# A GNN and mixture-of-experts layer on one core: x rebuilt instead of read again, four routing parts instead of five, gates, scatters and closing placed elsewhere

### What is the reference?

```python
# N = 6250 rows, D = 256, 106250 edges sorted by dst, 16 experts, top 2, F = 512, all float32
xn = layernorm(x)
agg = segment_sum(xn[src] * edge_weight[:, None], dst)                  # graph part
q, k, v = split(xn @ Wqkv.T, 3); k, v = inst_norm(k), inst_norm(v)      # 8 heads of 64
attn = (q @ (k.T @ v)) / N                                             # linear attention over all rows
x2 = x + agg @ gnn_w + attn @ Wout.T + bout
y = layernorm(x2)
logits = y @ gate_w + gate_b; top 2 experts, softmax over the two
moe = sum over the two of w_e * (relu(y @ w1[e] + b1[e]) @ w2[e] + b2[e])
z = y + moe
out = x2 + layernorm(z) * gamma + beta
```

### Which lines change?

- `mix` no longer reads x again from DRAM. X2 holds the normalized row; VectorE multiplies it by the kept standard deviation (`std0`) and adds the bias, and the mean goes in with the products, in the two instructions that were there before.
- The parts are (0, 16, 30, 42, 49) instead of (0, 14, 26, 35, 42, 49). With `NPOS`, that makes 47 + 43 + 39 + 29 = 158 positions of experts instead of 43 + 39 + 33 + 29 + 29 = 173.
- `plan()` is written anew: a group's gate is put at least 8 us (by its own clock) after its mix, `rank` and `slots` 4 and 8 us after the part's last gate, and the scatter two batches after `slots` instead of three; the time allowed in a slot has 6 us of lag instead of 3.
- Closing goes by two tiles instead of up to four. One buffer of its own (`fin_room`) lets some closings stand beside the gathers, with their picks put into GpSimd's queue a batch ahead of the gathers' end of use; six buffers in the ring serve the rest.
- `accs` is one buffer instead of two; a skipped position is told from `etab` itself, and `taken` is gone.

```diff
--- before.py
+++ after.py
@@ -47,7 +47,7 @@
 W2BROW = W2ROW + D
 
 
-PT = (0, 14, 26, 35, 42, NT)
+PT = (0, 16, 30, 42, NT)
 NPART = len(PT) - 1
 MOST = max(b - a for a, b in zip(PT, PT[1:]))
 ROWS_OF = [min(N, PT[p + 1] * P) - PT[p] * P for p in range(NPART)]
@@ -60,12 +60,11 @@
 XROWS = [max(NPOS[i::2]) * TS + 2 * P for i in range(2)]
 DUMMY = NPOS[-1] * TS
 WB = 3
-XA = 6
 XB = 4
 MG = 2
 GROUPS = [(a + i, min(a + i + MG, b)) for a, b in zip(PT, PT[1:]) for i in range(0, b - a, MG)]
-FG = 4
-FB = 3
+FG = 2
+EB, TB = 1, 6
 FIN = [(a + i, min(a + i + FG, b)) for a, b in zip(PT, PT[1:]) for i in range(0, b - a, FG)]
 FIN_OF = [[f for f in range(len(FIN)) if PART[FIN[f][0]] == p] for p in range(NPART)]
 SLACK = 6
@@ -83,8 +82,9 @@
 
 
 
-GATHER, EDGES_PE, KV_PE, MID_PE, MIX_PE, GATE_PE, TAKEN_PE, LEFT_PE = 1.254, 2.1, 5.0, 11.0, 2.1, 1.0, 3.75, 1.5
-LAG = 3.0
+GATHER, SCATTER = 1.254, 1.28
+EDGES_PE, KV_PE, MID_PE, MIX_PE, GATE_PE, TAKEN_PE, LEFT_PE = 2.4, 5.0, 11.0, 2.2, 1.0, 3.9, 1.6
+LAG, BEHIND = 6.0, 8.0
 
 
 def plan():
@@ -92,33 +92,43 @@
 
     slots = [[] for _ in range(NB + 1)]
     pool = [[] for _ in range(NB + 1)]
-    kvs = list(range(NT))
-    mixes, gates, routes = list(range(len(GROUPS))), [], []
-    tiles, ready = [], {}
-    landed, now = 0.0, 0.0
-    todo, begun_fins = list(range(len(FIN))), []
-
-    def emit(work, b, part_ready):
-
-        if routes:
-            what, p = routes.pop(0)
+    kvs, mixes, gates, routes = list(range(NT)), list(range(len(GROUPS))), [], []
+    tiles, ready, mixed_at, over = [], {}, {}, {}
+    fins, opened = list(range(len(FIN))), []
+    now, landed = 0.0, 0.0
+
+    def pool_time(b):
+        n = sum(2 * (PT[w[1] + 1] - PT[w[1]]) if w[0] == "scatter" else 2 * (FIN[w[1]][1] - FIN[w[1]][0]) for w in pool[b])
+        return SCATTER * n
+
+    def gate_due(b, hurry):
+        if not gates:
+            return False
+        return hurry or now >= mixed_at[gates[0]] + BEHIND
+
+    def one(work, b, hurry):
+
+        if routes and (hurry or now >= routes[0][2]):
+            what, p, _ = routes.pop(0)
             work.append((what, p))
             if what == "slots":
-                ready[p] = b + 4
-                pool[min(b + 3, NB)].append(("scatter", p))
+                at = min(b + 2 - (not tiles), NB)
+                ready[p] = at + 1
+                pool[at].append(("scatter", p))
                 tiles.extend((p, j) for j in range(NPOS[p]))
             return 0.5
-        if len(gates) > 1 or gates and not (mixes and complete(GROUPS[mixes[0]][1] - 1) <= b):
+        if gate_due(b, hurry):
             g = gates.pop(0)
             work.append(("gate", g))
             if GROUPS[g][1] in PT:
                 p = PART[GROUPS[g][0]]
-                routes.extend([("rank", p), ("slots", p)])
+                routes.extend([("rank", p, now + 4.0), ("slots", p, now + 8.0)])
             return GATE_PE * (GROUPS[g][1] - GROUPS[g][0])
-        if mixes and complete(GROUPS[mixes[0]][1] - 1) <= b:
+        if mixes and complete(GROUPS[mixes[0]][1] - 1) <= b and len(gates) < 3:
             g = mixes.pop(0)
             gates.append(g)
             work.append(("mix", g))
+            mixed_at[g] = now + MIX_PE
             return MIX_PE * (GROUPS[g][1] - GROUPS[g][0])
         return 0.0
 
@@ -127,48 +137,71 @@
             return 0.0
         p, j = tiles.pop(0)
         work.append(("moe", p, j))
+        if j == NPOS[p] - 1:
+            over[p] = b
         return TAKEN_PE if j < SURE[p] + 9 else LEFT_PE
+
+    free_from = [0] * EB
     for b in range(NB):
         landed += GATHER * BT
         now = max(now, landed) + EDGES_PE
-        until = landed + GATHER * (BT + sum(2 * (PT[w[1] + 1] - PT[w[1]]) for w in pool[b])) + LAG
+        until = landed + GATHER * BT + pool_time(b) + LAG
+        work = slots[b]
+        for f, at in opened:
+            if at == b:
+                work.append(("fin1", f))
+        if fins and PART[FIN[fins[0]][0]] in over and over[PART[FIN[fins[0]][0]]] < b and b + 5 < NB:
+            buffer = len(opened) % EB
+            if free_from[buffer] <= b + 1:
+                f = fins.pop(0)
+                pool[b + 1].append(("pick", f))
+                opened.append((f, b + 3))
+                free_from[buffer] = b + 5
         while now < until:
             before = now
             if kvs:
-                slots[b].append(("kv", kvs.pop(0)))
+                work.append(("kv", kvs.pop(0)))
                 now += KV_PE
                 if not kvs:
                     slots[b + 1].append(("mid", 0))
                 continue
             if ("mid", 0) in slots[b + 1]:
                 break
-            if slots[b] == [("mid", 0)]:
+            if work == [("mid", 0)]:
                 now += MID_PE
-            now += emit(slots[b], b, ready)
-            now += expert(slots[b], b)
+            now += one(work, b, False)
+            now += expert(work, b)
+            if now == before:
+                now += one(work, b, True)
             if now == before:
                 break
-        landed += GATHER * sum(2 * (PT[w[1] + 1] - PT[w[1]]) for w in pool[b])
-    tail = slots[NB]
-    while mixes or gates or routes:
-        emit(tail, NB - 1 if False else NB, ready)
-        if len(tiles) and ready[tiles[0][0]] < NB + 3:
-            expert(tail, NB + 3)
-
-    def next_fin():
-        if begun_fins:
-            tail.append(("fin2", begun_fins.pop()))
-        if todo and (PART[FIN[todo[0]][0]] < (tiles[0][0] if tiles else NPART)):
-            begun_fins.append(todo[0])
-            tail.append(("fin1", todo.pop(0)))
-    while tiles:
-        next_fin()
-        for _ in range(3):
-            expert(tail, NB + 4)
-    while todo or begun_fins:
-        next_fin()
-    picks = [("pick", w[1]) for w in tail if w[0] == "fin1"]
-    pool[NB] = [w for w in pool[NB] if w[1] < NPART - 1] + picks[:2] + [("scatter", NPART - 1)] + picks[2:]
+        work += [("fin2", f) for f, at in opened if at == b]
+        landed += pool_time(b)
+    tail, end, last = slots[NB], pool[NB], NPART - 1
+    assert not end
+    rows_at, waiting, closing = None, [], []
+    while mixes or gates or routes or tiles or fins or waiting or closing:
+        before = now
+        if mixes or gates or routes:
+            now += one(tail, NB, not tiles)
+            if end and end[-1] == ("scatter", last):
+                landed = max(landed, now) + 2 * SCATTER * (NT - PT[last])
+                rows_at, ready[last] = landed + 4.0, 0
+        if tiles and (tiles[0][0] < last or rows_at is not None and now >= rows_at):
+            now += expert(tail, NB + 9)
+        if closing:
+            tail.append(("fin2", closing.pop()))
+        elif waiting and waiting[0][1] <= now:
+            closing.append(waiting[0][0])
+            tail.append(("fin1", waiting.pop(0)[0]))
+        while fins and len(waiting) < 4 and PART[FIN[fins[0]][0]] in over and (rows_at is not None or len(waiting) < 2):
+            f = fins.pop(0)
+            end.append(("pick", f))
+            landed = max(landed, now + (4.0 if PART[FIN[f][0]] == last else 0.0)) + 2 * SCATTER * (FIN[f][1] - FIN[f][0])
+            waiting.append((f, landed + 3.0))
+        if now == before:
+            now += 1.0
+        assert now < 5000.0
     return slots, pool
 
 
@@ -177,6 +210,7 @@
 MIXES = [w[1] for w in ORDER if w[0] == "mix"]
 GATES = [w[1] for w in ORDER if w[0] == "gate"]
 FINS = [w[1] for w in ORDER if w[0] == "fin1"]
+EARLY_FINS = sum(w[0] == "fin1" for b in range(NB) for w in SLOTS[b])
 MIX_AT = {q: n for n, q in enumerate(q for g in MIXES for q in range(*GROUPS[g]))}
 GATE_AT = {q: n for n, q in enumerate(q for g in GATES for q in range(*GROUPS[g]))}
 _AT = {w[:2]: n for n, w in enumerate(ORDER)}
@@ -202,7 +236,8 @@
 
 def fin_buffer(f):
 
-    return FINS.index(f) % FB
+    n = FINS.index(f)
+    return n % EB if n < EARLY_FINS else EB + (n - EARLY_FINS) % TB
 
 
 def fin_before(f):
@@ -241,7 +276,7 @@
         ring = sb("ring", [P, 2 * BT, D])
         S = [sb(f"S{i}", [P, BT, W]) for i in range(2)]
         Pm = [sb(f"Pm{i}", [P, P]) for i in range(2)]
-        accs = [sb(f"accs{i}", [P, D]) for i in range(2)]
+        accs = sb("accs", [P, D])
         tT = [sb(f"tT{i}", [P, D]) for i in range(2)]
         gnn_sb = sb("gnn_sb", [P, KD, D])
         M = sb("M", [P, KD, D])
@@ -284,6 +319,7 @@
         cmp_t = take(max(NPOS), E)
         yo = [take(D) for _ in range(2)]
 
+        fin_room = sb("fin_room", [P, EB * 2 * FG, D])
         dstrel = sb("dstrel", [P, ET])
         ew = sb("ew", [P, ET])
         src_sb = sb("src_sb", [P, ET], I32)
@@ -305,6 +341,7 @@
         bn = sb("bn", [P, CH, 6])
         mv = sb("mv", [P, NT, 2])
         rstd = sb("rstd", [P, NT])
+        std0 = sb("std0", [P, NT])
         nmr = sb("nmr", [P, NT])
         f_bn = sb("f_bn", [P, FG, 6])
         f_mv = sb("f_mv", [P, FG, 2])
@@ -317,7 +354,6 @@
         prob = sb("prob", [P, 2, NT])
```

(58 more changed lines are left out.)

### What does the profiler show before the change?

One profiled execution on the slowest core, in us unless ns is written; L12 is line 12 of the kernel. 1 busy time (PEld: TensorE's weight loads), 2 busy tenths in 40 slices (PEclk: granted clock), 3 DMA queues, 4 the chain that ended last, 5 costly groups with the idle time before them and its releaser, 6 DMA issues. The chain is left out here.

```text
span 1689.8 us, 25340 instructions
## 1 busy us (share of the span) xinstructions
PE 1207.4 (71%) x7570; PEld 939.6 (56%) x7570; DVE 595.5 (35%) x1834; ACT 471.2 (28%) x1288; POOL 1004.9 (59%) x1090
## 2 busy tenths in 40 slices
PE   0299999977652798895439887849787697737770
PEld 0155555545531677784228776738676586636660
DVE  7355554534341022224202223222232122554444
ACT  4044343322210233332113332313233232312220
POOL 3577777776367776664677655776567333444233
PEclk9999999997765899997669999879898898978895
DMA  9495333333234767985357777777797777678883
GB/s 337 138 315 169 106 104 105 107 114 105 63 116 148 231 214 265 311 314 164 123 193 228 272 276 270 270 241 237 243 328 272 266 249 244 231 246 267 318 311 105
DMA packets 173617, 363.98 MB, mean 215 GB/s; under 512 B 27968, under 2 KB 109248, under 8 KB 173344
## 3 DMA queue, kind: packets, MB, share of 16 engines
q1 hardware_dynamic: 80896, 186.89, 31.6%
q0 software_dynamic: 49296, 134.68, 25.8%
q10 hardware_dynamic: 43280, 40.65, 7.2%
HBM read 302.20 MB, written 59.90 MB: 214 GB/s over the span
## 5 line engine op out<-in xcount | busy, mean ns | idle before, releaser
L641 POOL DMA_INDIRECT ring<-normed_rows,src_sb x831 | 796.0, 958 | 456.8 <-issue 283.3
L1264 PE MATMUL ps<-room 128*128 128x128 f32 x2368 | 317.0, 291 | 28.3 <-DMA room<-in_w1b 19.6
L1277 PE MATMUL ps<-room 128*128 128x256 f32 x1184 | 292.8, 392 | 44.8 <-issue 41.0
L1264 PEld LDWEIGHTS ps<-room 128*128 128x128 f32 x2368 | 303.7, 208 | 33.8 <-issue 23.2
L1277 PEld LDWEIGHTS ps<-room 128*128 128x128 f32 x1184 | 221.4, 197 | 72.9 <-issue 44.2
L1075 DVE TENSOR_TENSOR desk<-ps,room 128x256 f32<-128x256 f32 x173 | 72.8, 422 | 525.0 <-PE ps L1277 495.2
L754 ACT ACTIVATE room<-ps,room 128x128 f32<-128x128 f32 x592 | 169.2, 369 | 196.3 <-PE ps L1264 193.7
L1140 PE MATMUL ps<-ring,S 128*32 128x256 f32 x1680 | 121.4, 428 | 134.9 <-issue 110.3
L632 POOL DMA_INDIRECT ring<-results_by_slot,slot_i x98 | 96.9, 989 | 152.0 <-DMA result<-ring 76.9
L1167 PE MATMUL ps<-room,tT 128*128 128x512 f32 x392 | 179.2, 600 | 0.1
L1157 PE MATMUL ps<-ident,X 128*128 128x128 f32 x294 | 75.2, 346 | 117.4 <-ACT X L715 92.9
(11 more groups left out here) (146 smaller groups left out, 1182.0 us busy)
## 6 DMA issues: line engine op xcount, KB each, us to landing
room<-in_w2b SPq DMA_DIRECT2D x119, 640.0 KB, 6.6
room<-in_w1b SPq DMA_DIRECT2D x119, 514.0 KB, 5.6
room<-rows_by_slot SPq DMA_DIRECT2D x173, 128.0 KB
results_by_slot<-desk ACTq DMA_DIRECT2D x173, 128.0 KB
ring<-normed_rows,src_sb POOLq DMA_INDIRECT x831
normed_rows<-X SPq DMA_DIRECT2D x7, 896.0 KB, 7.9
X<-in_x ACTq DMA_DIRECT2D x49, 128.0 KB, 2.6
result<-ring SPq DMA_DIRECT2D x49, 128.0 KB, 4.0
```

The lines of the kernel that those rows point to most:

```text
L641: pool.indirect_dma_start(out=ring[:, b % 2 * BT + m, :], out_offset=None, in_=table, in_offset=bass.IndirectOffsetOnAxis(ap=src_sb[:, b * ...
L1264: mm = pe.matmul(hps[:, f * TS:(f + 1) * TS], w1_sb[g % WB][:, k * F + f * P:k * F + (f + 1) * P], xgT[s][:, k, :], start=(k == 0), stop=( ...
L1277: mm = pe.matmul(ops, hT[s][:, f, :], w2_sb[g % WB][:, f * D:(f + 1) * D], start=(f == 0), stop=(f == FC - 1))
```

### How fast was the old version?

| | |
|---|---|
| median of 3 runs | 1697.1 us |
| profiled execution | 1691.5 us, its span 1689.8 us |
| mean granted TensorE clock | 0.87 |
| busy: TensorE, GpSimd | 1207.4 us (71%), 1004.9 us (59%) |
| busy: VectorE, ScalarE | 595.5 us (35%), 471.2 us (28%) |
| DMA | 363.98 MB, mean 215 GB/s |
| chain that ended last | no engine or line in it has over 1% of the span |

### What happened to the run time?

The edit saved 3.2% of the run time.

The kernel after the change takes 1639.5 us (median of 4 runs, 1632.8 to 1642.8) against 1695.9 us before: a ratio of 0.9675, 95% interval 0.9605 to 0.9745, so 56 us faster. The profiled execution has a span of 1631.1 us, with a mean granted TensorE clock of 0.872; before it was 1689.8 us and 0.87.

What follows compares the result with a forecast made beforehand. GpSimd's issues set the pace while gathers run, but TensorE's work and stalls set the end. Positions 42, gates 40 and end 10, less 20 charged, save 72 us: 1697 - 72 = 1625 us, range 1570 to 1675.

Steps and rivals of the forecast that it cites:

- TensorE's work and its stalls set the end: Whole kernel: GpSimd's issues pace the gathers, but TensorE's work and stalls, not GpSimd, set the end; shortening TensorE's order shortens the kernel.
- Fewer positions, 42 us: TensorE's expert positions, 173 to 158: about 9 fewer taken, 37 us, plus some 5 us for six skipped tests.
- The gates and x, 40 us: TensorE's 92.9 us of waits for the normalized row: two thirds, 60 us, gone by rebuilt x and later gates; 40 come through.
- Added up: Sum of the terms for the whole kernel: 42 + 40 + 10 - 20 = 72 us saved.
- The strongest way to lose: During gathers: larger parts come ready later, TensorE lacks tiles, picks and slots delay gathers 60 us or more; about 1710 us.
- The end, 10 us: After the gathers: finer closing saves about 5 us, the hole at 1450 to 1500 us about 5 more.
- The charge, 20 us: Costs set against the gains: 10 us for early picks in front of gathers, 10 for a lower TensorE clock.
- The other half, a lower clock: TensorE throughout: when fuller it may be granted less clock than now, charged at 10 us.

### Why was the prediction right, and where its steps were not?

The forecast was 1625 us, in a range of 1570 to 1675; measured were 1639.5. Direction and range hold. That the sum came out near was partly luck: 82 us for positions and gates were 34, and 10 us for the end were 26 to 28, so one error of 48 us too much stood beside one of some 17 too little and a charge of 20, of which at most some 10 can be seen.

- **The main cause.** Two things of like size made the kernel 56 us faster. The first is closing by two tiles with six buffers, one stage to a position, behind the last batch. Put alone into the old kernel it took the time from 1692.7 to 1666.4 us (ratio 0.9856, interval 0.9810 to 0.9901); with the old closing put back, the new kernel without its early closings went from 1629.2 to 1657.0 us, 28 more. GpSimd's wait for a buffer to be stored fell from 76.9 to 6.9 us, VectorE's 30.5 us of waits for late picks, which stood ahead of the experts' additions, were gone, and the stretch behind the last batch of gathers shrank from 290.8 to 265.0 us with the same 992 matmuls. The second, 34 us, is what shortened TensorE's order and its waits beside the gathers, the rebuilt x and the four parts: on top of that closing x took it to 1634.4 us, the parts to 1643.5, both to 1632.2. The other placing of gates and scatters and the early closings added nothing that the runs can tell.
- **"TensorE's work and its stalls set the end."** Only in part. Behind the last batch this is so. Beside the gathers TensorE and GpSimd hold each other up by turns: in the new kernel TensorE waits 192.7 us for gathers and GpSimd 61.6 us for TensorE up to the last batch. With the five old parts put back, ten more positions are taken there, and TensorE's waits before the edge matmuls shrink by 69 us while the kernel takes only 5 us more.
- **Fewer positions, 42 us.** The count was right: 138 taken instead of 148, nine were forecast. The price was not. On top of the new closing four parts gave 23 us; on top of the rebuilt x as well they gave 2 (1634.4 to 1632.2), and undone alone in the new kernel they cost 5, and the two intervals overlap. The last batch did come 39 to 44 us sooner with them, as much as was forecast, but the larger parts leave six more positions behind it in the old plan, and the stretch there grew from 265.0 to 288.0 us, or from 257.4 to 284.7 with x rebuilt. In the new kernel the plan leaves 43 behind, as many as before the change, so all ten positions saved lay beside the gathers.
- **The gates and x, 40 us.** The step said that two thirds of TensorE's 92.9 us of waits for the normalized row would go, and 40 us come through. The waits fell to 70.7 us, by 22. No gain by the gate put 8 us behind its mix shows: with the gates as before the waits were 63.1 us up to the last batch against 65.7. The rebuilt x does work. Added to the old kernel with the new closing it cut TensorE's waits for the normalized row up to the last batch from 88.7 to 64.1 us and GpSimd's waits for TensorE from 174.8 to 150.0, and the last batch came 22 us sooner. These three agree within 3 us, which fits a path in which VectorE no longer waits for a read (171.2 us of such waits there), the normalized row comes sooner, the next batch's edge matmuls start sooner, and GpSimd may gather again. But it is not the only way to shorten these waits: four parts with x still read brought them to 69.3 us, and in the new kernel, with x read again, they were 66.3 us against 65.7. The rebuilt x gave 32 us by medians where it was added, and about 12 us where the new kernel lost it; in that last case neither of the two waits rose, so its path there is open.
- **Added up.** This is the step that failed most. 42 and 40 were summed as if independent; together they gave 34 us (1666.4 to 1632.2), not 82. Alone they gave 32 and 23. The traces show three parts of the miss: the rebuilt x was worth some 30 us and not 40, the parts gave back 23 to 27 of their 39 to 44 us behind the last batch, and together the two saved 41 us of span where alone they saved 30 and 21. Beside the gathers they did nearly add up (last batch 22, 44 and together 61 us sooner). The strongest way to lose was drawn from the same fact, that TensorE runs out of tiles and picks hold the gathers back. Something of both did happen: TensorE's longest wait for gathers is 62.7 us, where its longest wait ahead of the same matmuls was 42.0 us before the change, and the early picks put the last batch 33 us later. But the last batch still came 17 us sooner than before, and the kernel did not lose.
- **The end, 10 us.** It gave 26 to 28 us. The step looked for gains in the last 40 us and in the hole at 1450 to 1500 us, but not in the stretch between, where TensorE was busy 109.9 of 150 us. It took the rest of that time for the price of experts, when part of it was waiting for closing that stood in VectorE's order. The row that would have told is GpSimd's wait for stores, 76.9 us in eight waits: a wait of an engine with nothing to do looks free, until one sees who stands behind its next transfer. The Trainium skill (Perfetto Trace Analysis, Optimization Strategy) says that the same gap coming again and again on an engine that should be full can mean too few buffers. The trace agrees as far as it goes: TensorE had ten such gaps behind the last batch, 29.8 us, with three buffers, and two, 6.1 us, with six and half the tiles in each; the number of buffers and the size of the groups were changed together.
- **The charge, 20 us.** Half was for the early picks: 40 us of issue for 32 of them, most of it absorbed by GpSimd's other waits. There are 24, 30 us of issue, and next to nothing was absorbed: against the kernel without early closings the last batch came 33 us later (1349.2 to 1382.1). GpSimd's waits for TensorE fell by 18 us, but 17.4 us of waits for the one buffer of the early closings came in their place. The end got 28 us shorter, in part since 52 of TensorE's matmuls also moved ahead of the last batch (its busy time there fell from 179.5 to 162.7 us). That leaves nothing won. The other half, a lower clock, did not come: the mean was 0.87 before and 0.872 after.

What stays open: why the parts add so little to the rebuilt x. The profiled executions differ by 12 us (spans 1633.9 and 1622.1) where the medians differ by 2, so some gain of the parts may be hidden in the spread; by the intervals of the four kernels an additive gain is ruled out. About 10 us of the overlap show in the traces, half of it before the last batch's end and half behind it. Whether the early closings cost 10 us or nothing wasn't settled either, nor whether more than one buffer for them would change that, nor how much of the closing's gain is due to small groups, to buffers or to their places.

### What carries over to other kernels?

Where two engines hold each other up through a ring of two batches, price a saving by the wait that it removes on the engine that gates the next transfer, look at what it leaves to the stretch behind, and don't add up two savings that nobody has measured together. Here the larger parts let the gathers end 44 us sooner and gave 23 us of it back behind them, and savings of 32 and 23 us gave 34 together. In a fixed order, put closing work in small pieces with enough buffers (26 to 28 us here, for both together), and look for waits of an engine off the critical path whose transfers stand ahead of critical work. Moving work out of the end pays only if the stretch that receives it has room: here closing 12 tiles beside the gathers cost 33 us of the gathers' time to save at most 28.

### What was not expected of the hardware?

No new behaviour showed. Two sizes are worth keeping from this kernel. An indirect transfer of 128 rows of 1 KB holds GpSimd for 0.96 us and 0.30 us follow it, the same before and after, so by an estimate from these two figures the 831 gathers alone take some 1045 us in either kernel. And in the stretch of 1500 to 1600 us the new kernel had a granted clock of 0.99 with TensorE busy 83.0 of 100 us, where the old one had 0.88 between 1500 and 1650 us with 109.9 of 150: the fuller stretch was not the slower one.
